# Set experts' first product: one set per matmul, or two sets per matmul

## The edit

The first product takes two neighbouring sets in one matmul: 64 columns of weights (two sets of 32) against 128 moving columns (the rows taken for both sets, side by side for each group). Each matmul writes 64 partitions x 128 columns; the quarters in which a set's weights meet its own rows are used, the crossed ones are not read. A block of four sets has 8 matmuls in place of 16, a PSUM bank is filled whole, and the eviction reads every second element of it.

```diff
-                    at = q % QB * NG
-                    for j in range(4):
-                        s = 4 * q + j
+                    at = q % QB * 2 * NG
+                    for j in range(2):
+                        s = 4 * q + 2 * j
                         for c in range(DC):
-                            ins = pe.matmul(ps_o[j * SF:(j + 1) * SF, q // QB % 2, at:at + NG],
-                                            f1_sb[:, c, s * SF:(s + 1) * SF], takenT[:, c, :, s],
-                                            start=c == 0, stop=c == DC - 1, tile_position=(0, j * SF),
+                            ins = pe.matmul(ps_o[2 * j * SF:2 * (j + 1) * SF, q // QB % 2, at:at + 2 * NG],
+                                            f1_sb[:, c, s * SF:(s + 2) * SF], takenT[:, c, :, s:s + 2],
+                                            start=c == 0, stop=c == DC - 1, tile_position=(0, 2 * j * SF),
                                             skip_group_check=True)
...
                     for j in range(4):
                         rows = slice(j * SF, (j + 1) * SF)
                         ins = act.activation(hidden[rows, q * QB:(q + 1) * QB, :, j * GT:(j + 1) * GT],
-                                             ps_o[rows, q % 2, 0:QB * NG]
-                                             .rearrange("p (q t g) -> p q t g", q=QB, g=GT), ACT.Relu)
+                                             ps_o[rows, q % 2, :]
+                                             .rearrange("p (q t g s) -> p q t g s", q=QB, g=GT, s=2)[:, :, :, :, j % 2],
+                                             ACT.Relu)
```

## The computation

```python
cont_logits = jnp.einsum('bgtd,des->bgtes', grouped, controller)
cont_logits = cont_logits + tie
cont_perm = (cont_logits == jnp.max(cont_logits, axis=-3, keepdims=True)).astype(x.dtype)
intermediate = jnp.einsum('bgtd,desf->bgtesf', grouped, f1)
inner = jnp.einsum('bgtesf,bgtes->bgesf', intermediate, cont_perm)
inner = jax.nn.relu(inner)
inter2 = jnp.einsum('bgesf,esfd->bgesd', inner, f2)
result = jnp.einsum('bgesd,bgtes->bgtd', inter2, cont_perm)
```

## The kernel as it stood

| what | us |
|---|---|
| median of 3 runs | 1317.19 (1316.91 to 1317.57) |
| the profiled execution's own time | 1316.37 |
| its span in the trace | 1314.8 |
| TensorE busy with matmuls, whole span | 1113.0 (85%) |
| VectorE busy | 619.3 (47%) |
| ScalarE busy | 462.4 (35%) |
| first product of the set experts, first to last matmul | 1232.4 to 1267.3 |

### Profiler output for the unedited kernel

One profiled execution on the slowest core, in us unless ns is written; L12 is line 12 of the kernel. 1 busy time (PEld: TensorE's weight loads), 2 busy tenths in 40 slices (PEclk: granted clock), 3 DMA queues, 4 the chain that ended last, 5 costly groups with the idle time before them and its releaser, 6 DMA issues. The chain is left out here.

```text
span 1314.8 us, 18731 instructions
## 1 busy us (share of the span) xinstructions
PE 1113.0 (85%) x6053; PEld 883.8 (67%) x6054; DVE 619.3 (47%) x1376; ACT 462.4 (35%) x866; POOL 134.9 (10%) x149
## 2 busy tenths in 40 slices
PE   1888955799989899860889999979999999976899
PEld 1334724688888788750678888867878788753674
DVE  8776645656646466545532222323423334354125
ACT  3974413454435344520223333221211212114333
POOL 3000001222322222235000000000000000001000
PEclk9899976899989899995889999989999999988999
DMA  3000083756668685724301442651312212011301
GB/s 108 1 2 1 0 294 109 281 182 242 243 236 293 236 290 184 280 95 128 129 1 68 163 164 99 227 185 32 105 65 95 104 64 72 1 68 64 129 10 57
DMA packets 79381, 167.84 MB, mean 128 GB/s; under 512 B 5808, under 2 KB 22624, under 8 KB 78816
## 3 DMA queue, kind: packets, MB, share of 16 engines
q1 hardware_dynamic: 72368, 149.58, 32.0%
q0 software_dynamic: 3360, 11.01, 2.7%
q10 hardware_dynamic: 3600, 6.56, 1.3%
HBM read 137.50 MB, written 29.62 MB: 127 GB/s over the span
## 5 line engine op out<-in xcount | busy, mean ns | idle before, releaser
L970 PE MATMUL ps_h<-rowsT,w_sb 128*128 128x128 f32 x1536 | 185.6, 284 | 17.1 <-DMA w_sb<-in_L_ffn_w 16.1
L970 PEld LDWEIGHTS ps_h<-rowsT,w_sb 128*128 128x128 f32 x1536 | 184.6, 201 | 20.9 <-issue 19.2
L102 PE MATMUL ps_y<-w_hl,hT_hl 128*128 128x512 f32 x576 | 143.6, 406 | 15.6 <-DVE hT_hl L1052 15.4
L102 PEld LDWEIGHTS ps_y<-w_hl,hT_hl 128*128 128x128 f32 x576 | 108.7, 192 | 44.5 <-DVE hT_hl L1052 19.9
L1117 PE MATMUL ps_a<-hw,countT 128*128 128x512 f32 x512 | 123.0, 392 | 6.2 <-DVE hw L1602 6.2
L1117 PEld LDWEIGHTS ps_a<-hw,countT 128*128 128x128 f32 x512 | 95.8, 188 | 28.5 <-issue 6.0
L102 PE MATMUL ps<-meanT,w_hl 128*128 128x512 f32 x384 | 94.2, 395 | 4.6 <-DVE w_hl L1426 4.6
L102 PE MATMUL ps<-xnT,w_hl 128*128 128x512 f32 x384 | 92.2, 389 | 0.0
L1575 ACT ACTIVATE z<-z,gate 128x512 f32<-128x512 f32 x32 | 23.2, 725 | 190.5 <-DVE z L1611 190.5
L102 PEld LDWEIGHTS ps<-meanT,w_hl 128*128 128x128 f32 x384 | 73.4, 191 | 20.4 <-DVE w_hl L1426 5.0
L1013 ACT ACTIVATE hT<-ps_h,b1T 128x128 f32<-128x128 f32 x192 | 54.7, 368 | 90.2 <-PE ps_h L970 90.0
(11 more groups left out here) (310 smaller groups left out, 1667.5 us busy)
## 6 DMA issues: line engine op xcount, KB each, us to landing
w_sb<-in_L_ffn_w SPq DMA_DIRECT2D x32, 2048.0 KB, 9.4
hT_dram<-h_hl SPq DMA_DIRECT2D x16, 1024.0 KB, 4.0
w<-in_L_gnn_Wl SPq DMA_DIRECT2D x8, 1024.0 KB, 6.6
w<-in_L_gnn_Wr SPq DMA_DIRECT2D x8, 1024.0 KB, 9.0
hT_first<-hT_dram SPq DMA_DIRECT2D x16, 512.0 KB, 4.4
hT_last<-hT_dram SPq DMA_DIRECT2D x16, 512.0 KB, 4.4
f_sb<-in_L_ffn_f SPq DMA_DIRECT2D x2, 4096.0 KB, 14.1
y_dram<-y_out ACTq DMA_DIRECT2D x25, 256.0 KB, 4.8
```

Of the source, the lines that this page charges most:

```text
L102: ins = pe.matmul(ps, left(a, i), right(b, i), start=start and u == 0, stop=stop and u == len(terms) - 1, **kw)
L970: ins = pe.matmul(ps_h[:, f, :], w1_sb[:, b, c, f * P:(f + 1) * P], rowsT[:, c, :], start=c == 0, stop=c == DC - 1)
```

## A guess before measuring

TensorE alone was taken to bound the stretch. The first product would fall from 34.47 to 29.2 us, 5.3 us less; less 0.5 us for pairs and eviction, a 4.7 us gain: 1312.5 us, range 1310.6 to 1316.6.

## Timing with the edit

Faster: a run takes 1.3% less time than it did.

| | before | with the change |
|---|---|---|
| median, us | 1317.38 (1316.91 to 1318.69, 4 runs) | 1301.37 (1296.62 to 1305.64, 4 runs) |
| ratio | | 0.9872 (95% interval 0.985 to 0.9893) |
| first product of the set experts, first start to last end, us | 34.81 | 18.42 |
| its MATMUL records | 512 | 256 |

What follows compares the result with a forecast made beforehand.

Steps and rivals of the forecast that it cites:

- What bounds the stretch: First product of the set experts: TensorE alone, unbroken for 34.47 us; ScalarE's evictions, about 1.5 us a bank, wait for it.
- the nearest price is the expert product, 114 ns each: First layer's f32 expert product, 128 moving columns, 64 in 7.31 us; by it the changed product takes 29.2 us, 5.3 less.
- a fixed part of 20 ns an instruction: First product: solved from 67 ns for 64 columns and 114 for 128; halving the count saves 256 x 20 = 5.1 us.
- the 67 ns: Price of each of 512 matmuls in the first product before the change, 34.47 us in all.
- The columns streamed stay the same, so the gain is only what an instruction costs beyond its columns: First product: matmuls halve to 256, columns of each double from 64 to 128, so only per-instruction cost is saved.
- the 5.1 us that the forecast gave it: First product: saving from halving the matmul count, 256 x 20 ns.
- The way to the slower side: First product: matmul doubles to 134 ns, stage stays 34.4 us, last four evictions rise from 1.53 to 2.5 us: 1318.2 us.
- The 0.5 us taken off: First product: deduction from the gain for the paired moving operand and the last eviction reading every second element.
- The count: First product: the forecast called 512 before and 256 after matmuls.

## Looking back

### Why the prediction was wrong

**The main cause.** The kernel got 16 us faster because 64 pairs of neighbouring floats stream through TensorE in the time of 64 separate floats, and so a record of 128 columns costs hardly more than one of 64 did: 18.42 us for 256 records (72 ns each) where 512 took 34.81 us (68 ns each). A record is one of the two MATMUL instructions that the profile shows for each f32 matmul. With every matmul of the change kept and only the two sets' rows moved 128 bytes apart, the product took 32.17 us: 13.75 us of the 16.39 that it gained hang on the pairs.

**What bounds the stretch: right.** TensorE alone, before and after. The product is unbroken in the chain of waits in both kernels, at the full clock (1.00).

**The failed step: "the nearest price is the expert product, 114 ns each".** The forecast took the price of a record with 128 moving columns from the first layer's experts, and got 256 x 114 = 29.2 us for the product. It measured 18.42 us, 72 ns a record. That price belongs to another case in two ways. First, that product has 128 weight columns and fills the array, so no two records stand on different column groups (parts of the array's columns that a narrower matmul has to itself). In trials, a record with 128 weight columns took 112 ns, for 64 unbroken moving columns as for 128. With narrower weights a record of 64 separate floats or of 64 pairs took 110 ns when all went to one column group, and 70 and 76 ns when the group changed after every four matmuls, as it does in both kernels. Second, the forecast solved 67 ns for 64 columns and 114 ns for 128 for a fixed part of 20 ns an instruction and a price a column. There is no such line through the two: the 67 ns are the price of 64 separate floats, and 64 unbroken ones in the same order took 33 ns.

**"The columns streamed stay the same, so the gain is only what an instruction costs beyond its columns": wrong.** In the kernel before, what was paid for was not columns but separate pieces, the floats lying 256 bytes apart. On one column group 64 separate floats took 110.0 ns and 64 pairs 110.4 ns, and 64 unbroken floats 56.0 ns; 128 unbroken floats took 109.6 ns, so there a pair costs no more than its two columns. The change halves the pieces of the whole product. What the halved count brings with no help from the pairs is the 2.6 us between 34.81 us before and 32.17 us with the sets apart, about half of the 5.1 us that the forecast gave it; the wider weights and the two column groups in place of four are part of that.

**The way to the slower side** named the scattered read of the moving operand, or the weight load, as what may set the 67 ns and would then double. It was right as to the read and wrong as to what follows: a price that nearly doubles with the columns is what the kernel with the sets apart shows (124.6 ns a record from first to last start), but neighbouring pairs escape it. The weight load it was not: with the weights of the kernel before and the moving floats laid unbroken, the product took 20.8 us.

**The 0.5 us taken off** for the pairs and for the eviction with a step of two: the eviction's part is not there, as four evictions took 1.5 us before and after. The pairs cost more than was taken off: with both sets' floats unbroken the product took 16.35 us, 2.1 less than with pairs.

**The count** was off in words: 512 and 256 are records, two for each matmul. Both prices were for records, so the sum did not suffer.

**Behind the explanation** stands the Trainium skill, Advanced Engine Details and Errata, section Memory Cachelines (SBUF Cachelines): on-chip memory has lines of 16 bytes, and a reader needs at least two hits on a line for full speed. The trace agrees: in a trial with 32 weight columns and 64 moving floats, floats 8 bytes apart took 34.9 ns a record, hardly more than unbroken ones (33.2), and floats 16 bytes apart 60.3.

### What to carry to other kernels

Before costing a change to a small matmul, look how its moving operand lies in memory: f32 elements 16 bytes or more apart cost about twice what unbroken ones do or more (110.0 against 56.0 ns a record on one column group), so a second float beside each comes nearly free, and a layout that makes the read unbroken gave most of the same gain with shape and order of the matmuls untouched (20.8 us against 34.8, where the change reached 18.4). Take the price of a record only from one with the same width of weights, the same order of column groups and the same way of lying in memory; width and order alone moved it between 14.5 and 112 ns for 64 unbroken columns. What looks like a saving of instructions should be tried with the instructions kept and the data moved apart.

### What was not expected of the hardware

- In trials with 32 weight columns and 64 moving floats, records on the four column groups overlap almost fully if the moving operand is unbroken and the group changes at every matmul: 14.5 ns a record against 56.0 on one group, 3.9 times. If it comes in separate floats, the same order gives 58.9 ns against 110.0, only 1.9 times.
- The kernel before with unbroken rows and the group changed at every matmul could not hold that price: bursts at 15.6 ns a record, then pauses, of 1.4 to 2.0 us with no other load and of 3.0 to 4.6 us beside a 4 MB load. Each time TensorE started again 1.2 to 1.5 us after a piece of 16,384 bytes on the instruction queue had come in. The Trainium skill, Runtime: NRT & Kernel Launch, section Instruction fetch mechanics, has code coming in blocks of 16 KiB, or 256 instructions, which fits those pieces and the 128 records with their 128 weight loads between pauses. The same section holds that the rate of issue hides the fetch; the pauses here go against that, if code is what was waited for, which was argued and not shown.
- With the pauses of 4.6 and 3.0 us the granted clock fell from 1.00 (2.4 GHz) in the burst before them to means of 0.59 and 0.67 in the bursts after them, partly at 1.2 GHz: 128 records took 3.23 us at 0.59, where they took 1.99 us at 1.00 with the load put off. So a faster product can pay twice for running dry. The two pauses of 1.9 and 2.0 us with unbroken rows alone left the clock at 1.00, and with the load put off it was 1.00 in the bursts up to the last, which had 0.87.
